# A layer of cosine products: five passes over the tokens against one pipeline of 32 units

### What does this kernel compute?

```python
def _quantum_attn(x, theta):                     # 16 heads of 8 channels
    a = x.reshape(B, S, NUM_HEADS, N_QUBITS) + theta
    cp = jnp.cumprod(jnp.cos(a), axis=-1)
    return jnp.concatenate([cp[..., -1:], cp[..., 1:]], axis=-1).reshape(B, S, E)

def _quantum_ffn(x, phi):
    return jnp.cos(phi) * jnp.cos(x[..., :N_QUBITS])

# on the layer's normed input u, t being the running sum of the network:
x1 = layernorm(u + _quantum_attn(u, theta)) * gamma1 + beta1
h  = relu(_quantum_ffn(x1, phi) @ w1.T + b1)     # 8 -> 2048
x2 = layernorm(x1 + h @ w2.T + b2) * gamma2 + beta2
t  = t + x2
```

### What was edited?

All stages of the layer become one block with one loop, unrolled in Python, of 42 turns t over the 32 units of 4 tiles. In one turn the engines work on different units: the input norm of unit t+6, angles and cosines of t+5, products and first sum of t+4, first norm of t+2, the narrow cosines of t+1, the matrix products of t, the second sum of t-1, and the last norm of t-3, added at t-4. All three norms are applied by GpSimd (before, ScalarE), which also multiplies by gamma1 and gamma2 and adds beta2 (before, VectorE). The factors of the first and second norm are computed for two units at a time. ScalarE takes the relu of 10 of the 16 banks of a unit, VectorE 6 (before, 8 and 8). A host function lays the weights out as they stand in SBUF, and two loads bring them in; no weight is turned on the chip. The removed stages are in the listing above; this is the core of what takes their place (`kept`, `cols`, `tiles4`, `eights` and `per_tile` only count semaphores and cut tiles).

```diff
+def quantum_rows(w):
...
+    nf, NU, NQ, SET = 2048 // P, TT // 4, 4, 4
...
+        W = sb("weights_in", [P, QW])
+        U, A, KR, CS = sb("normed", [P, 3, BANK]), sb("angle", [P, 2, BANK]), sb("turns", [P, BANK]), sb("cosine", [P, 2, BANK])
+        U2, U3 = sb("first_norm", [P, BANK]), sb("second_norm", [P, BANK])
+        CQ, KQ = sb("q_angle", [P, 2, 32]), sb("q_turns", [P, 32])
+        SQ = sb("q_cosine", [P, 32])
+        QS, QT = sb("q_block", [P, 2, 4, 4, 32]), sb("q_T", [P, 2, BANK])
+        HR = sb("hidden_rows", [P, 2, 4, BANK])
+        FS = sb("ffn_out", [P, 2, BANK])
...
+        TURNS = range(-6, NU + 4)
...
+        def by_scalar(q):
+            return (0, 2) if q % 2 == 0 else (0, 1, 2)
...
+        @block.sync
+        def _(sp):
+            sp.dma_start(W[:, 20 * P:QW], d["quantum"][:, 20 * P:QW]).then_inc(loaded, 16)
+            sp.dma_start(W[:, 0:20 * P], d["quantum"][:, 0:20 * P]).then_inc(w_loaded, 16)
...
+            def norm(n, dst, src, ready):
+                for k in range(4):
+                    t = 4 * n + k
+                    last = pool.tensor_scalar(dst[:, k * P:(k + 1) * P], src[:, t * P:(t + 1) * P], N.scale[:, t:t + 1], N.shift[:, t:t + 1], ALU.mult, ALU.add)
+                last.then_inc(ready, 1)
+            def products(n):
+                pool.wait_ge(cs_ready, 1 + n + 1)
+                c = eights(CS[:, n % 2, :])
+                for k in range(1, 8):
+                    ins = pool.tensor_tensor(c[:, :, k], c[:, :, k], c[:, :, k - 1], ALU.mult)
+                    if k < 7:
+                        ins.then_inc(cp_step, 1)
+                        pool.wait_ge(cp_step, 1 + 6 * n + k)
+                    else:
+                        ins.then_inc(prod_ready, 1)
+            pool.memset(QS[:, :, :, :, :], 0.0).then_inc(prep, 1)
+            pool.wait_ge(prep, 1 + 1)
+            pool.memset(QS[:, :, :, :, 8:9], 1.0).then_inc(prep, 1)
+            for t in TURNS:
+                if exists(t + 4):
+                    products(t + 4)
+                if exists(t + 2):
+                    n = t + 2
+                    pool.wait_ge(sc1, 1 + n // 2 + 1)
+                    if n:
+                        pool.wait_ge(x1_ready, 1 + n)
+                    norm(n, U2, V, b_step)
+                    pool.wait_ge(b_step, 1 + n + 1)
+                    pool.tensor_tensor(tiles4(U2[:, :]), tiles4(U2[:, :]), per_tile(G1), ALU.mult).then_inc(u2_ready, 1)
+                if exists(t + 6):
+                    n = t + 6
+                    if n >= 3:
+                        pool.wait_ge(w_ready, 1 + n - 2)
+                    norm(n, U[:, n % 3, :], T, u_ready)
+                if exists(t - 3):
+                    n = t - 3
+                    pool.wait_ge(sc2, 1 + n // 2 + 1)
+                    if n:
+                        pool.wait_ge(t_sum, 1 + n)
+                    norm(n, U3, V, d_step)
+                    pool.wait_ge(d_step, 1 + 2 * n + 1)
+                    pool.tensor_tensor(tiles4(U3[:, :]), tiles4(U3[:, :]), per_tile(G2), ALU.mult).then_inc(d_step, 1)
+                    pool.wait_ge(d_step, 1 + 2 * n + 2)
+                    pool.tensor_tensor(tiles4(U3[:, :]), tiles4(U3[:, :]), per_tile(B2R), ALU.add).then_inc(u3_ready, 1)
...
+        @block.scalar
...
+            for t in TURNS:
+                for q in range(NQ):
+                    if exists(t):
+                        for g in by_scalar(q):
+                            a.wait_ge(h_ready, 1 + (t * NQ + q) * SET + g + 1)
+                            a.activation(HR[:, q % 2, g, :], hp[:, g, :], ACT.Relu).then_inc(ha, 1)
                     if q == 0:
+                        if exists(t + 1):
+                            q_cosines(t + 1)
+                        if exists(t - 1):
+                            store_out(t - 1)
+                    elif q == 1:
+                        if exists(t + 5):
+                            cosines(t + 5)
+                    elif q == 2:
+                        if exists(t + 1):
+                            store_q(t + 1)
+                        if t % 2 == 0 and exists(t - 1):
+                            N.scalar(a, var2, std2, t // 2, 4 * (t - 2), 4 * t)
+                    elif t % 2 and exists(t + 4):
+                        N.scalar(a, var1, std1, (t + 5) // 2, 4 * (t + 3), 4 * (t + 5))
+            N.scalar(a, var3, std3)
...
+        @block.tensor
...
+            for t in range(-1, NU + 1):
+                for q in range(NQ):
+                    if exists(t):
+                        hidden(t, q)
+                    if q and exists(t):
+                        second(t, q - 1)
+                    elif q == 0 and exists(t - 1):
+                        second(t - 1, NQ - 1)
+                    if q == 1 and exists(t - 1):
+                        turn_out(t - 1)
+                    if q == 2 and exists(t + 1):
+                        turn_q(t + 1)
...
+        @block.vector
+            def angles(n):
+                v.wait_ge(u_ready, 1 + n + 1)
+                if n >= 2:
+                    v.wait_ge(cs_ready, 1 + n - 1)
+                a = A[:, n % 2, :]
+                angle_ch(v.scalar_tensor_tensor(eights(a), eights(U[:, n % 3, :]), INV2PI, TH8.unsqueeze(1).to_broadcast([P, BANK // 8, 8]), ALU.mult, ALU.add))
+                angle_ch(v.tensor_scalar(KR[:, :], a, ROUND, ROUND, ALU.add, ALU.subtract))
+                v.tensor_tensor(a, a, KR[:, :], ALU.subtract).then_inc(a_ready, 1)
+            def first_sum(n):
...
+            def stats(n, src, ready):
...
+            def x1(n):
+                v.wait_ge(u2_ready, 1 + n + 1)
+                w = tiles4(V[:, cols(n)])
+                v.tensor_tensor(w, tiles4(U2[:, :]), per_tile(B1), ALU.add).then_inc(x1_ready, 1)
+                v.wait_ge(x1_ready, 1 + n + 1)
+                if n >= 2:
+                    v.wait_ge(sq_ready, 1 + n - 1)
+                cq = CQ[:, n % 2, :]
+                q_ch(v.tensor_scalar(eights(cq), w[:, :, 0:8], INV2PI, 0.25, ALU.mult, ALU.add))
+                q_ch(v.tensor_scalar(KQ[:, :], cq, ROUND, ROUND, ALU.add, ALU.subtract))
+                v.tensor_tensor(cq, cq, KQ[:, :], ALU.subtract).then_inc(qa_ready, 1)
+            def q_block(n):
...
+            def add_out(n):
+                v.wait_ge(ft_ready, 1 + n + 1)
+                v.tensor_tensor(V[:, cols(n)], V[:, cols(n)], fp[:, :], ALU.add).then_inc(vsum, 1)
+                v.wait_ge(vsum, 1 + n + 1)
+                stats(n, V, v2_ready)
+            def add_tokens(n):
+                v.wait_ge(u3_ready, 1 + n + 1)
+                v.tensor_tensor(T[:, cols(n)], T[:, cols(n)], U3[:, :], ALU.add).then_inc(t_sum, 1)
...
+            for t in TURNS:
+                for q in range(NQ):
+                    if exists(t):
+                        for g in range(SET):
+                            if g not in by_scalar(q):
+                                v.wait_ge(h_ready, 1 + (t * NQ + q) * SET + g + 1)
+                                v.tensor_scalar(HR[:, q % 2, g, :], hp[:, g, :], 0.0, None, ALU.max).then_inc(hv, 1)
+                    if q == 0:
+                        if t % 2 == 0 and exists(t + 2):
+                            N.factors(v, norm_ch, std1, t // 2 + 2, 4 * (t + 2), 4 * (t + 4))
+                            v.sem_inc(sc1, 1)
+                        if t % 2 and exists(t - 2):
+                            N.factors(v, norm_ch, std2, (t - 1) // 2, 4 * (t - 3), 4 * (t - 1))
+                            v.sem_inc(sc2, 1)
+                        if exists(t + 5):
+                            angles(t + 5)
+                        if exists(t - 4):
+                            add_tokens(t - 4)
+                    elif q == 1:
+                        if exists(t + 1):
+                            q_block(t + 1)
+                        if exists(t - 1):
+                            add_out(t - 1)
+                        if exists(t - 4):
+                            v.wait_ge(t_sum, 1 + t - 3)
+                            stats(t - 4, T, t_stats)
+                    elif q == 2:
+                        if exists(t + 4):
+                            first_sum(t + 4)
+                        if t % 2 == 0 and exists(t - 1):
+                            v.wait_ge(v2_ready, 1 + t)
+                            N.moments(v, norm_ch, var2, 4 * (t - 2), 4 * t)
+                    else:
+                        if t % 2 and exists(t + 4):
+                            v.wait_ge(v_ready, 1 + t + 5)
+                            N.moments(v, norm_ch, var1, 4 * (t + 3), 4 * (t + 5))
+                        if exists(t + 2):
+                            x1(t + 2)
+            v.wait_ge(t_stats, 1 + NU)
+            N.moments(v, norm_ch, var3)
+            N.factors(v, norm_ch, std3)
```

More of the change, by code:

```diff
@@ L1517 @@
 TT = NB * NT
-GT = 8
-GW = GT * P
-NG = TT // GT
 INV2PI, TWOPI = float(1.0 / (2.0 * np.pi)), 6.283185
@@ L1601, in _ @@
```

(185 more changed lines are left out.)

160 lines of the change are left out of this document (removed).

### What did one profiled run look like?

The page is one execution under the profiler, slowest core; times in us unless marked ns, Lnnn a source line. Parts: engine busy times, 40 slices in busy tenths (PEclk is TensorE's granted clock), DMA queues, the critical chain, the costliest instruction groups (busy, mean ns, idle before and its releaser), DMA issues. The chain is left out here.

```text
span 8532.0 us, 101768 instructions
## 1 busy us (share of the span) xinstructions
PE 6731.9 (79%) x37262; PEld 2340.4 (27%) x37262; DVE 6260.8 (73%) x12006; ACT 5496.7 (64%) x4244; POOL 1769.6 (21%) x1553
## 2 busy tenths in 40 slices
PE   8999999996887329993967777678877778677886
PEld 3333333322443203331422111222222222222222
DVE  6777777776765563336887777889978988789885
ACT  3222322213555252223579999999999999899995
POOL 5655666550001220002610000000000000000002
PEclk9999999997888559996989999899999999999998
DMA  1000000000010000000000000000000000000000
GB/s 48 1 1 1 1 1 1 1 1 24 23 26 13 7 0 0 0 0 3 1 6 1 1 1 1 1 1 1 1 11 1 1 1 1 11 1 1 1 1 23
DMA packets 24154, 45.64 MB, mean 5 GB/s; under 512 B 10394, under 2 KB 13724, under 8 KB 22558
## 3 DMA queue, kind: packets, MB, share of 16 engines
q1 hardware_dynamic: 23710, 39.67, 1.5%
HBM read 14.49 MB, written 8.39 MB: 3 GB/s over the span
## 5 line engine op out<-in xcount | busy, mean ns | idle before, releaser
L2438 ACT ACTIVATE aa_tanh<-aa_tanh 128x4096 f32<-128x4096 f32 (+8 forms) x1280 | 3687.6, 2966 | 119.3 <-DVE aa_tanh L2615 119.1
L2615 DVE TENSOR_SCALAR aa_tanh<-aa_f_times,aa_g_bias 128x1024 f32<-128x1024 f32 (+18 forms) x5120 | 2979.8, 644 | 594.0 <-PE aa_scores L2483 589.7
L2483 PE MATMUL aa_scores<-aa_tanh,aa_w_spread 128*32 128x512 f32 (+8 forms) x18432 | 2181.6, 588 | 823.5 <-ACT aa_tanh L2438 728.8
L2483 PEld LDWEIGHTS aa_scores<-aa_tanh,aa_w_spread 128*32 128x32 f32 x18432 | 584.6, 113 | 2254.5 <-ACT aa_tanh L2438 1048.4
L278 POOL TENSOR_TENSOR near_tap_weights<-near_hat_y_mask,near_hat_x 128x1024 f32<-128x1024 f32 x400 | 938.0, 2366 | 475.0 <-PE near_weights_spread L570 466.3
L584 PE MATMUL near_out_sum<-near_weighted,near_w_out 128*128 128x512 f32 x1984 | 1001.1, 628 | 24.0 <-DVE near_weighted L357 13.5
L570 PE MATMUL near_weights_spread<-near_tap_weights,near_spread_consts 36*64 36x512 f32 x6272 | 801.0, 611 | 19.2 <-DVE near_weighted L357 13.1
L2497 PE MATMUL aa_out_sum<-aa_weights,aa_normed 128*128 128x512 f32 (+3 forms) x1152 | 649.5, 648 | 120.6 <-DVE aa_weights L2624 120.6
L346 DVE TENSOR_TENSOR near_weighted<-near_weights_spread,near_values 128x1024 f32<-128x1024 f32 x496 | 589.6, 1220 | 154.3 <-PE near_weights_spread L570 154.2
L346 DVE TENSOR_TENSOR near_weights_spread<-near_weights_spread,near_values 128x1024 f32<-128x1024 f32 x288 | 354.0, 1229 | 342.4 <-PE near_weights_spread L570 342.4
L2405 POOL TENSOR_SCALAR aa_group_normed<-x_rows,norm_scale,aa_shift_plus 128x128 f32<-128x128 f32 x96 | 75.8, 802 | 2452.6 <-PE aa_turned L2524 1780.0
(11 more groups left out here) (372 smaller groups left out, 7141.9 us busy)
## 6 DMA issues: line engine op xcount, KB each, us to landing
l_taps<-l_scan_in_out SPq DMA_DIRECT2D x256, 64.0 KB, 2.0
x_rows<-in_x SPq DMA_DIRECT2D x4, 2048.0 KB, 14.0
out_x<-x_rows SPq DMA_DIRECT2D x4, 2048.0 KB, 6.3
qa_x<-in_L_attn_w SPq DMA_DIRECT2D x1, 1024.0 KB, 5.8
L_ffn_expert_w<-in_L_ffn_expert_w SPq DMA_DIRECT2D x2, 512.0 KB
near_spread_consts<-in_deform_consts SPq DMA_DIRECT2D x1, 805.5 KB, 8.2
l_weights<-in_mamba SPq DMA_DIRECT2D x1, 557.0 KB
consts_sb<-in_consts SPq DMA_DIRECT2D x1, 516.5 KB
```

What stands on the lines that cost most here:

```text
L2438: a.activation(TH[:, (4 * n + tt) % PLACES, 0:length], TH[:, (4 * n + tt) % PLACES, 0:length], ACT.Tanh).then_inc(th_ready, 1)
L2483: last = t.matmul(sp_[32 * q:32 * q + 32, n % 2, s:e], W2S[:, tt, :], TH[:, (4 * n + tt) % PLACES, o + s:o + e], start=tt == 0, stop=tt == ...
L2615: ins = v.tensor_scalar(TH[:, (4 * n + tt) % PLACES, at[q]:at[q] + w - s], FR[:, m % 2, lo + s:CHUNK], GB[:, key:key + 1], None, ALU.add)
```

### How fast was the old version?

| What | us |
|---|---|
| median of 3 runs | 8531.46 |
| the profiled execution, its own time | 8533.87 |
| its span in the trace | 8532.0 |
| TensorE (PE) busy, whole span | 6731.9 (79%) |
| VectorE (DVE) busy, whole span | 6260.8 (73%) |
| ScalarE (ACT) busy, whole span | 5496.7 (64%) |
| GpSimd (POOL) busy, whole span | 1769.6 (21%) |
| PE busy in the 120 us from 2950 to 3070 (cosines and products) | 0.00 |
| PE busy in the 50 us from 3090 to 3140 (first norm) | 0.00 |
| PE busy in the 10 us from 3140 to 3150, when the unit loop begins | 3.21 |
| PE busy in the 20 us from 3810 to 3830, when the unit loop ends | 18.74 |
| PE busy in the 10 us from 3830 to 3840 | 0.00 |
| PE busy in the 10 us from 3960 to 3970, when the next layer begins | 1.48 |

### What did the forecast say?

The prediction took TensorE to bound the unit loop: 8 load + 40 filling + 698 loop + 28 draining = 774 us against 1047 for the layer, 273 us less, so 8258 us, range 8225 to 8320.

### Faster or slower?

The kernel now needs 4.1% less time.

Four runs took 8174.4 to 8186.69 us, median 8183.55; the kernel before, over the four runs it is compared with, has a median of 8534.43 us. The ratio is 0.9588, 95% interval 0.9571 to 0.9605: 350.9 us, or 4.1%, faster.

The account below looks back on a forecast made before the run.

Parts of the forecast that it names:

- TensorE still sets the pace: Unit loop: VectorE 14 us, ScalarE 11 and GpSimd 12 (under 18 at worst) per unit fit under TensorE's 21.3 us.
- a unit costs TensorE 21.3 us, as before, and that waits in order raise it to 21.8: Unit loop: 680/32 = 21.3 us of unchanged TensorE work; in-order waits between four engines make it 21.8, 698 us in all.
- the 74 us of the miss: Whole kernel: the measured 8183.55 us lies 74 us below the forecast 8258 us.
- filling the pipeline costs 8 us of loading and 40 us of turns, and draining it 28 us: Before the first product, load about 8 us and six filling turns about 40; after the last, norms and statistics about 28.
- The turning of the weights: Start of the old layer: turning the weights took some 30 us, counted within the forecast gain of 273 us.
- the gain is the idle TensorE time around the loop: Outside the old unit loop: 360 us with TensorE all but idle, to be laid beside its work; whole gain 273 us.
- the 76 above: Forecast time outside the new unit loop: load 8 us, filling turns 40, last norms and final statistics 28.
- hand-overs might stretch a unit beyond 30.5 us: Unit loop: ordered hand-overs among VectorE, ScalarE and GpSimd make the kernel slower, about 8555 us at 31 a unit; slower: 0.02.

### Why was the prediction wrong?

The main cause of the measured 350.9 us (8534.43 to 8183.55) is that the stages around the matrix products now run beside them. With the same instructions, but the front stages of all units (input norm to the first norm's factors) run ahead of the first product, the kernel took 8343.14 us, 159.6 us more than the kernel after; with the last norm and the sum of all units run behind the last product, 8341.47 us, 157.9 us more; with both, 8497.4 us, 313.9 us more. A second, smaller cause is the end of each turn of the unit loop, which the unrolled kernel does not have: the kernel before with all 32 units in one loop body took 8488.22 us, 42.8 us less than with 4.

**That TensorE still sets the pace, since the other engines fit under it: right.** The prediction had VectorE at 14 us a unit, ScalarE at 11 and GpSimd at 12; where all stages run, from 3095 to 3494.8 us, they are busy for 14.0, 10.2 and 12.4 us of each unit of 19.9. TensorE is busy for 633.8 of the 640 us from 2955 to 3595, and its hidden products wait 4.3 us in all.

**That a unit costs TensorE 21.3 us, as before, and that waits in order raise it to 21.8: wrong, and this is the step that failed.** The loop took 638.0 us where 698 were forecast, 60 of the 74 us of the miss. The 21.3 us were the whole unit loop divided by 32, and so held what is no work: at the end of each turn of 4 units TensorE was idle for 0.78 and 2.31 us, and its granted clock then fell to half for 6.8 us, where eight hidden instructions took 2.09 us, not 1.14. The prediction read the mean, 618.5 of 640 us busy at a granted clock of 0.96, as TensorE at its own limit. Unrolled, the loop has no ends and a unit takes 19.9 us. That the ends were the cause was shown on the old kernel: 32 units in the body brought the loop from 682.2 to 636.3 us, 2 units in it to 710.7 us; of the 46 us of the first step 21 were idle time and 25 slower products. The waits in order, put at 0.5 us a unit, added next to nothing: 638.0 us against those 636.3, with the other engines' work beside it.

The Trainium skill, "TensorE: Matmul & The Clock Gate", in "HAM oscillation — how this bites in real kernels", says that a wait for data between bursts of products drops the clock, so that each burst starts cold. This case agrees in kind, with waits for other engines: the granted clock fell from 1.00 to 0.50 behind each of the seven ends inside the old loop.

**That filling the pipeline costs 8 us of loading and 40 us of turns, and draining it 28 us: right in kind, the first too large by 13 us, the rest of the miss but for 1 us.** From the first load to the first hidden product it took 34.7 us, not 48: the weights' load (6.0 us to landing) lies partly beside the first norms, and the fill turns take 5 to 9 us. Behind the last transpose it took 26.8 us. The turning of the weights was put at some 30 us of the old time; with its loads it took 19.1 us from the first load to the first input norm, and 4.5 us are left.

**That the gain is the idle TensorE time around the loop: right.** The stretches from the first weight load to the first hidden product and from the last transpose to the next layer shrank together from 367.7 to 61.5 us, 306 us. The forecast had this part at 289 us (1047 for the old layer, less 682 for its loop, less the 76 above), and the loop at 16 us longer, where it became 44 shorter.

**That hand-overs might stretch a unit beyond 30.5 us (30.3 by the prediction's own terms, 1047 less 76, over 32) and so make the kernel slower: it did not happen,** and nothing in the trace comes near it. The longest wait of a hidden product is 3.6 us, once, at the start.

### What carries over to other kernels?

A loop's length divided by its units is not what a unit costs on its slowest engine: look for the ends of turns, and take the unit from a stretch between two of them at the full clock. Stages whose work sits on other engines than the bottleneck's can be hidden nearly whole, even if their own work becomes dearer by the move (the last norm and what follows it, run alone, went from 139 to 185 us, and only 26.8 us of it stay in sight behind the loop); add up each engine's work per unit first, and see that it stays under the slowest engine's. If a full pipeline is too much to write, making the body of the old pipelined loop 8 times longer gave 42.8 us here by itself, with one number changed.

### What was not expected of the hardware?

The clock's price does not grow with the number of gaps. With 8 loop ends the same products took 24.6 us more than with 1, with 16 ends only 3.9 us more again, though the idle time was about 3.0 us an end in both. The granted clock fell to half behind every end inside the loop. With ends 85 us apart it stayed there for 6.8 us each time (7 of 7); with ends 44 us apart it stayed for 3.4 us in 12 of 15 cases and for 6.8 us in the other 3. What decides between the two stays open.

GpSimd's norm of one tile has no fixed price. With the same shapes it took 484 ns as input norm and 627 ns as first norm in the kernel after; with the front stages of all units run ahead of the products, beside VectorE's angles, first sums and statistics, the input norm took 634 ns, and the first norm, now in a loop without them, 453 ns. The rows of that kernel, then the last norm of the kernel with the last norms and sums of all units run behind the last product:

```profile
L1697 POOL TENSOR_SCALAR qa_normed<-x_rows,norm_scale,norm_shift 128x128 f32<-128x128 f32 x128 | 79.8, 634 | 0.0
L1697 POOL TENSOR_SCALAR qa_first_norm<-qa_x,norm_scale,norm_shift 128x128 f32<-128x128 f32 x128 | 56.1, 453 | 305.6 <-DVE qa_x L1878 305.6
```

```profile
L1697 POOL TENSOR_SCALAR qa_second_norm<-qa_x,norm_scale,norm_shift 128x128 f32<-128x128 f32 x126 | 55.3, 453 | 28.3 <-DVE x_rows L1904 28.3
```

So it depends on what lies beside it. The Trainium skill, "GPSIMD Engine Reference", in "8. Key points", says that GpSimd shares its SBUF interfaces with VectorE and that the two get in each other's way for some kinds of VectorE instructions; the rows agree with that, but no run here isolated it.
